# Blur of a padded image on 13 overlapping tiles instead of 9 joined ones, in an eight-core kernel of blur, group norm and mixed max pooling

## What was changed

The blur uses 13 tiles that overlap by 3 columns, each with 5 result columns and all its input in itself, so that one product replaces two. Nine tiles are resident; tiles 9 to 12 are loaded into the places of tiles 0 to 3 when those are used up. The lag tables are moved into the first load of constants. The image comes in six pieces, the last of them behind the first tile. The first tile is blurred ahead of the statistics' product. One pair group follows each of the tiles 3 to 10. The smallest pool is made in 7 chunks for 8, the results lie in two rings of two banks, and the score's steps begin one chunk later on VectorE.

```diff
--- before.py
+++ after.py
...
-XT_CUTS = [0, 17, 33, 49, 57, 65]
+XT_CUTS = [0, 9, 17, 33, 49, 57, 65]
...
-TILE_COLS = -(-(BLUR_COLS + LAG) // TCOL)
-LAST_TILE = (BLUR_COLS + LAG - (TILE_COLS - 1) * TCOL) * IROWS
-AHEAD = TCOL - LAG
-MAT_COLS = (TCOL + LAG) * OROWS
-BANKS = 2 * (TILE_COLS - 1) + 1
-CONV_RING = 4
-
-
-
-CUTS1 = [0, 6, 14, 22, 30, 38, 46, 54, 64]
+OCOLS = TCOL - LAG
+TILE_COLS = BLUR_COLS // OCOLS
+MAT_COLS = OCOLS * OROWS
+XC_RING = 9
+CONV_RING = 2
+
+
+
+CUTS1 = [0, 8, 18, 28, 38, 48, 58, 64]
...
-def bank_of(place):
-
-    return min(2 * (place // TCOL) + 2, BANKS)
+def tiles_of(place):
+
+    return min(place // OCOLS + 1, TILE_COLS)
...
-SHIFT_AFTER = 1
-WOVEN = {2: 1, 3: 1, 4: 1, 5: 2, 6: 1, 7: 2, 8: 1}
+SHIFT_AFTER = 2
+WOVEN = {3: 1, 4: 1, 5: 1, 6: 1, 7: 1, 8: 1, 9: 1, 10: 1}
 SQUARED = {g: 2 for g in range(4, 12)}
 SQUARES_SUMMED = 13
 OWN_SUM_AFTER = (2, 2)
 OWN_STD_AT = 17
 OWN_HID_AFTER = (3, 2)
-SCORE_AFTER = (3, 3)
-LOADS = ["xc0", "xc1", "xc2", "sample", "consts", "xc3", "region0", "xc4", "region1", "xc5", "region2", "xc6", "region3",
-         "xc7", "xc8", "region4", "region5"]
+SCORE_AFTER = (4, 0)
+LOADS = ["xt0", "xt1", "xt2", "xt3", "xt4", "mats", "xc0", "xt5", "xc1", "xc2", "sample", "xc3", "consts", "region0", "xc4",
+         "region1", "xc5", "region2", "xc6", "region3", "xc7", "region4", "xc8", "region5"]
...
-        conv_ps = [bank(f"conv_ps{i}") for i in range(CONV_RING)]
+        conv_ps = [ctx.enter_context(nc.psum_tensor(f"conv_ps{i}", [P, 1024], F32)) for i in range(CONV_RING)]
...
-                    rows = P if i + 1 < TILE_COLS else LAST_TILE
-                    sp.dma_start(blur_in[0:rows, i], own_c[0:rows, i]).then_inc(xc_in[i], 16)
+                    sp.dma_start(blur_in[:, i], own_c[:, i]).then_inc(xc_in[i], 16)
...
-            load("xt0")
-            load("xt1")
-            load("xt2")
             sp.dma_start(cst[:, 0:FIRST_CONST], consts[:, 0:FIRST_CONST]).then_inc(first_in, 16)
-            load("xt3")
-            load("xt4")
-            sp.dma_start(blur_mat[:], blur_mats).then_inc(mats_in, 16)
             for name in LOADS:
                 load(name)
             sp.dma_start(par[:], params).then_inc(params_in, 16)
+            for t in range(XC_RING, TILE_COLS):
+                sp.wait_ge(conv_done, 2 * (t - XC_RING + 1))
+                sp.dma_start(blur_in[:, t - XC_RING], own_c[:, t]).then_inc(xc_in[t], 16)
...
-            pool.wait_ge(consts_in, 16)
...
             def blur(t):
-                last = t + 1 == TILE_COLS
                 pe.wait_ge(xc_in[t], 16)
-                if not last:
-                    pe.wait_ge(xc_in[t + 1], 16)
-                outs = 1 if last else TCOL
                 for r in range(ROW_TILES):
-                    bank_no = 2 * t + (0 if last else r // HALF_TILES)
-                    top = 0 if last else r // HALF_TILES * HALF_ROWS
-                    if r % HALF_TILES == 0 and not (last and r) and bank_no >= CONV_RING:
-                        pe.wait_ge(blurred, bank_no - CONV_RING + 1)
-                    a = r // HALF_TILES * HALF_ROWS + r % HALF_TILES * OROWS
-                    b = min(a + OROWS, (r // HALF_TILES + 1) * HALF_ROWS)
-                    dst = conv_ps[bank_no % CONV_RING][:, 0:outs * (H if last else HALF_ROWS)].rearrange("p (w h) -> p w h", w=outs)
-                    for ahead in range(1 if last else 2):
-                        rows = LAST_TILE if t + ahead + 1 == TILE_COLS else P
-                        first = AHEAD if ahead else 0
-                        for half in range(2):
-                            mine = slice(half * OWN, (half + 1) * OWN)
-                            mats = blur_mat[0:rows, half * MAT_COLS:(half + 1) * MAT_COLS].rearrange("p (o q) -> p o q", q=OROWS)
-                            mat = mats[:, TCOL:TCOL + LAG, 0:b - a] if ahead else mats[:, 0:outs, 0:b - a]
-                            mm = nc.tensor.matmul(dst[mine, first:outs, a - top:b - top], blur_in[0:rows, t + ahead, r, mine], mat,
-                                                  start=(ahead == 0), stop=(ahead == 1 or last))
-                    if r == ROW_TILES - 1 or (r == HALF_TILES - 1 and not last):
+                    if r % HALF_TILES == 0 and t >= CONV_RING:
+                        pe.wait_ge(blurred, 2 * (t - CONV_RING) + r // HALF_TILES + 1)
+                    top = r // HALF_TILES * HALF_ROWS
+                    a = top + r % HALF_TILES * OROWS
+                    b = min(a + OROWS, top + HALF_ROWS)
+                    dst = conv_ps[t % CONV_RING][:, r // HALF_TILES * 512:][:, 0:OCOLS * HALF_ROWS].rearrange("p (w h) -> p w h", w=OCOLS)
+                    for half in range(2):
+                        mine = slice(half * OWN, (half + 1) * OWN)
+                        mats = blur_mat[:, half * MAT_COLS:(half + 1) * MAT_COLS].rearrange("p (o q) -> p o q", q=OROWS)
+                        mm = nc.tensor.matmul(dst[mine, :, a - top:b - top], blur_in[:, t % XC_RING, r, mine], mats[:, :, 0:b - a],
+                                              start=True, stop=True)
+                    if r % HALF_TILES == HALF_TILES - 1:
                         mm.then_inc(conv_done, 1)
...
+            pe.wait_ge(mats_in, 16)
+            blur(0)
             own_mean(0)
             own_mean(1)
-            pe.wait_ge(mats_in, 16)
             done = 0
             for t in range(TILE_COLS):
-                blur(t)
+                if t:
+                    blur(t)
...
-            def add_blur(n):
-                dve.wait_ge(conv_done, n + 1)
-                if n + 1 == BANKS:
-                    mine, mixed = own[:, HALF:HALF + 1], conv_ps[n % CONV_RING][:, 0:H].rearrange("p (w h) -> p w h", w=1)
-                else:
-                    w, h = n // 2 * TCOL, n % 2 * HALF_ROWS
-                    mine, mixed = own[:, w:w + TCOL, h:h + HALF_ROWS], conv_ps[n % CONV_RING][:].rearrange("p (w h) -> p w h", w=TCOL)
-                stt(mine, mixed, own_r[:], mine, ALU.mult, ALU.add).then_inc(blurred, 1)
+            def add_blur(t):
+                for half in range(2):
+                    rows = slice(half * HALF_ROWS, (half + 1) * HALF_ROWS)
+                    mine = own[:, t * OCOLS:(t + 1) * OCOLS, rows]
+                    mixed = conv_ps[t % CONV_RING][:, half * 512:][:, 0:OCOLS * HALF_ROWS].rearrange("p (w h) -> p w h", w=OCOLS)
+                    dve.wait_ge(conv_done, 2 * t + half + 1)
+                    stt(mine, mixed, own_r[:], mine, ALU.mult, ALU.add).then_inc(blurred, 1)
+
+            def take_tile(t):
+                add_blur(t)
+                if t == 0:
+                    own_scales()
+                if t == 1:
+                    dve.wait_ge(sample_in, 16)
+                    reduce(sample_sum[:], sample, AX.X, ALU.add).then_inc(sampled, 1)
...
-            for t in range(TILE_COLS - 1):
-                add_blur(2 * t)
-                add_blur(2 * t + 1)
-                if t == 0:
-                    own_scales()
-                    dve.wait_ge(sample_in, 16)
-                    reduce(sample_sum[:], sample, AX.X, ALU.add).then_inc(sampled, 1)
-                if t + 2 == TILE_COLS:
-                    add_blur(2 * t + 2)
-                if t:
-                    row_pairs(t - 1)
-                column_pairs(t)
-                if t:
-                    rows1(t - 1)
-                columns1(t)
+            tiles = 0
+            for c in range(CHUNKS1):
+                while tiles < tiles_of(CUTS1[c + 1] + 1):
+                    take_tile(tiles)
+                    tiles += 1
+                if c:
+                    row_pairs(c - 1)
+                column_pairs(c)
+                if tiles < TILE_COLS:
+                    take_tile(tiles)
+                    tiles += 1
+                if c:
+                    rows1(c - 1)
+                columns1(c)
...
-    mats = np.zeros((TCOL, IROWS, 2, TCOL + LAG, OROWS), np.float32)
-    for n in range(TCOL + LAG):
-        ahead, o = (0, n) if n < TCOL else (TCOL, n - TCOL + AHEAD)
-        for c in range(TCOL):
-            j = c - o + ahead
-            if 0 <= j < KS:
-                for q in range(OROWS):
-                    mats[c, q:q + KS, 0, n, q] = flipped[:, KS - 1 - j]
-                    mats[c, q:q + KS, 1, n, q] = flipped[:, j]
+    mats = np.zeros((TCOL, IROWS, 2, OCOLS, OROWS), np.float32)
+    for o in range(OCOLS):
+        for j in range(KS):
+            for q in range(OROWS):
+                mats[o + j, q:q + KS, 0, o, q] = flipped[:, KS - 1 - j]
+                mats[o + j, q:q + KS, 1, o, q] = flipped[:, j]
```

More of the change, by code:

```diff
@@ L123 @@
 C_TAPS = C_GROUP + P
-FIRST_CONST = C_TAPS + 2 * KS * KS
+C_LAGC = C_TAPS + 2 * KS * KS
+C_LAGR = C_LAGC + LAGC * NC
+FIRST_CONST = C_LAGR + KS * NR
 C_EYE = FIRST_CONST
@@ L128 @@
 C_TURN = C_EYES + QUAD
-C_LAGC = C_TURN + (BLOCKS - 1) * P
-C_LAGR = C_LAGC + LAGC * NC
-C_THRESH = C_LAGR + KS * NR
+C_THRESH = C_TURN + (BLOCKS - 1) * P
```

(28 more changed lines are left out.)

## What the kernel has to compute

```python
# x: (2, 256, 128, 128) float32
x = x + blur(group_norm(x), kernel4x4)        # 32 groups, wrap padding, depthwise 4x4
x = x + mix(group_norm(x), w1, b1, w2, b2)
# mix: a score for each channel from the channel means (two small layers),
# then frac_b * maxpool_(q+1)(x) + frac_s * maxpool_q(x) + x,
# with the pools of sizes 1, 3, 5, 7, 9, 11, 13 and q chosen by the score
```

## Baseline

| | before |
|---|---|
| median of 3 runs | 203.51 us (201.81 to 203.65) |
| the profiled execution | 202.91 us, span of its slowest core 201.1 us |
| TensorE matmuls busy | 152.5 us (76%) |
| VectorE busy | 156.7 us (78%) |
| ScalarE busy | 68.4 us (34%) |
| DMA packets | 32.39 MB, mean 161 GB/s |
| spans of the cores | 193.6 to 201.1 us, granted TensorE clock 0.898 to 0.830 |

### Its profile

How to read it: one execution, slowest core, us unless ns; L and a number is a source line. 1 busy time by engine, 2 the same in 40 slices (tenths; PEclk the granted TensorE clock), 3 DMA queues, 4 the chain that set the end, 5 groups by cost and what they waited for, 6 DMA issues and landing times.

```text
span 201.1 us, 5718 instructions; the slowest of 8 cores (193.6 to 201.1 us)
## 1 busy us (share of the span) xinstructions
PE 152.5 (76%) x2562; PEld 127.6 (63%) x2562; DVE 156.7 (78%) x163; ACT 68.4 (34%) x143; POOL 30.3 (15%) x82
## 2 busy tenths in 40 slices
PE   0000597976899999999999999970189999998930
PEld 0000596965899789989999999960137778642310
DVE  0458449999995823999999997099999999999810
ACT  2000002222068509999666310000003424142280
POOL 3007768998000000000000000000000000000000
PEclk9999999999699999988888886555558888888875
DMA  5999999999957506687893000000000000005537
GB/s 170 256 288 336 316 345 319 334 311 266 333 194 234 173 10 215 196 299 236 241 313 151 13 0 3 0 0 13 0 3 3 3 16 5 3 2 212 212 130 288
DMA packets 7961, 32.39 MB, mean 161 GB/s; under 512 B 960, under 2 KB 1984, under 8 KB 7168
## 3 DMA queue, kind: packets, MB, share of 16 engines
q1 hardware_dynamic: 5200, 19.50, 29.7%
q10 hardware_dynamic: 2736, 12.52, 19.5%
HBM read 27.50 MB, written 4.19 MB: 158 GB/s over the span
## 4 chain that ended last, share of the span: by engine, by line
PE 65%; DMA 9%; DVE 7%; issue 7%; ACT 6%; SPq 2%; ACTq 1%
PE pair_ps L449 23%; PE conv_ps L435 14%; PE conv_ps L515 9%; DMA low<-in_own_c 9%; PE pair_ps L515 6%; PE pair_ps L487 5%; ACT shift_ps L617 2%; DVE along L768 2%; DVE high L793 2%; PE conv_ps L558 2%; ACT own L658 2%; PE pair_ps L558 1%; PE shift_ps L515 1%; PE small_ps L515 1%; ACT high L606 1%
## 5 line engine op out<-in xcount | busy, mean ns | idle before, releaser
L449 PE MATMUL pair_ps<-high 128*64 128x154 f32 x512 | 41.4, 326 | 2.5 <-issue 2.5
L449 PEld LDWEIGHTS pair_ps<-high 128*64 128x64 f32 x512 | 39.2, 152 | 3.1 <-issue 2.8
L435 PE MATMUL conv_ps<-blur_mat,low 128*64 128x104 f32 (+6 forms) x680 | 31.6, 246 | 2.9 <-issue 2.8
L435 PEld LDWEIGHTS conv_ps<-blur_mat,low 128*64 128x64 f32 (+1 forms) x680 | 29.4, 144 | 5.3 <-issue 3.6
L768 DVE TENSOR_TENSOR along<-low 128x2048 f32<-128x2048 f32 x12 | 27.5, 2290 | 0.7
L793 DVE TENSOR_TENSOR low<-along 128x2048 f32<-128x2048 f32 x12 | 27.4, 2285 | 0.0
L606 ACT ACTIVATE high<-high,neg_shift 128x1024 f32<-128x1024 f32 x16 | 19.0, 1187 | 15.6 <-DMA high<-in_groups_x 15.5
L710 DVE SCALAR_TENSOR_TENSOR own<-conv_ps,own_r,own 128x512 f32<-128x512 f32 (+1 forms) x17 | 11.9, 720 | 13.8 <-PE conv_ps L435 13.8
L449 PE MATMUL pair_ps<-low,high 128*64 128x154 f32 x256 | 20.0, 314 | 0.3 <-ACT pairs L611 0.3
L449 PEld LDWEIGHTS pair_ps<-low,high 128*64 128x64 f32 x256 | 18.4, 145 | 0.9 <-ACT high L606 0.8
L686 DVE BATCH_NORM_STATS2 bn<-own 128x6 f32<-128x512 f32 x16 | 10.0, 681 | 10.0 <-DMA own<-in_own_t 10.0
(11 more groups left out here) (172 smaller groups left out, 261.1 us busy)
## 6 DMA issues: line engine op xcount, KB each, us to landing
high<-in_groups_x ACTq DMA_DIRECT2D x12, 665.0 KB, 5.5
low<-in_own_c SPq DMA_DIRECT2D x8, 640.0 KB, 20.4
low<-in_groups_x ACTq DMA_DIRECT2D x6, 665.0 KB, 6.2
out<-own SPq DMA_DIRECT2D x3, 1024.0 KB, 4.1
high<-in_groups_x SPq DMA_DIRECT2D x4, 665.0 KB, 26.4
own<-in_own_t SPq DMA_DIRECT2D x2, 1024.0 KB, 11.9
low<-in_groups_x SPq DMA_DIRECT2D x2, 665.0 KB, 21.2
own<-in_own_t SPq DMA_DIRECT2D x1, 1088.0 KB, 7.2
```

The costliest lines, as they stand in the source:

```text
L435: mm = nc.tensor.matmul(dst[mine, first:outs, a - top:b - top], blur_in[0:rows, t + ahead, r, mine], mat, start=(ahead == 0), stop=(ahead ...
L449: mm = nc.tensor.matmul(dst[mine], packed[g % PACKS][:, n * PATCH:(n + 1) * PATCH], region[g % TILES][:, r:r + NR, c:c + NC], start=(turn ...
```

## On the chip

New time over old: 1.0089, so slower.

| | before | after |
|---|---|---|
| median of 10 runs | 203.28 us | 204.97 us (204.46 to 205.69) |
| ratio, 95% interval | 1 | 1.0089 (1.0068 to 1.011) |
| profiled execution, span of its slowest core | 202.91 us, 201.1 us | 204.81 us, 203.0 us |
| spans of the cores | 193.6 to 201.1 us | 198.6 to 203.0 us |
| granted TensorE clock of the cores | 0.830 to 0.898 | 0.792 to 0.826 |

The account below looks back on a forecast made before the run. Transfers were taken to bound the blur: the 7.5 us saved goes to waiting, TensorE's lag of some 4 us plus a group cancels against what it regains, pair groups end near 118 us, total 202.5 us; range 196.5 to 208 us.

Parts of the forecast that it names:

- The step that added up the transfers: Blur loads: 22.9 MB until tile 12, the 8.2 MB left after 50 us ending at 75 to 78 us.
- the 7.5 us forecast: Blur products on TensorE: 160 of 680 instructions removed, so the blur costs 7.5 us less, all spent waiting for transfers.
- where the kernel before stood: End of the blur before the change: 72.75 us, with 9 pair groups done.
- some 4 us plus a group: TensorE at the blur's end, about 77 us with 8 groups done: that far behind the kernel before.
- the give-back: TensorE regains part of its lag by a longer full clock and overtaking tiles; cancels the lag to within a microsecond.
- The other part of the give-back: Tiles may overtake regions in the load queues, which puts the blur's end nearer 70 us.
- the forecast end of the pair groups: TensorE's last pair group: near 118 us, against 119.2 us before.
- not on the path: VectorE: 26 smaller pieces for 17 cost it a microsecond or so, without bearing on the total.

Follow-up runs that it names:

- two variants with all loads: Changed kernel with the score's steps one chunk earlier on VectorE, 202.25 us; changed kernel with blur products of the even row tiles issued twice, 202.34 us.
- the four kernels: Changed kernel with: tiles 9 to 12 not loaded, 197.85 us; even row tiles' products twice, 202.34 us; both edits, 200.38 us; score's steps one chunk earlier, 202.25 us.

## Afterwards

### Why the prediction was wrong in its direction

**The main cause.** The change took 9.4 us of products off TensorE (31.6 to 22.2 us busy), and the time did not fall, because the last blur tile cannot be worked on before its data lands: 3 MB more must come in, the last tile lands at 74.7 us, and the blur ends at 77.2 us where it ended at 78.4 us before. From 22 us to the blur's end TensorE was idle for 13.1 us in place of 6.1 us. All that follows, five more pools on VectorE and sixteen pair groups on TensorE, starts from there. With the 2.6 MB of late tiles not loaded, on a second chip, the blur ended at 70.8 to 73.3 us, and the kernel took 197.85 us, where two variants with all loads took 202.25 and 202.34 us. With half of the blur's products issued twice, 8 us more of them, the blur's end moved by less than 2 us (77.5 to 79.2 us in the mean). The 1.2 us won at the blur's end were then lost behind it, as told below, and the kernel came out 0.9% slower.

**What held.** The step that added up the transfers (22.9 MB until the last tile, at 287 to 333 GB/s, so landed at 75 to 78 us, blur over at 77 us with eight groups done) came out at 74.7 and 77.2 us; 23.5 MB had moved by 76 us. That the time saved on products would be spent waiting is what the trace shows: 7.1 us more of idle time, with 9.4 us saved in place of the 7.5 us forecast. A row that bears on the rate: 322 to 335 GB/s in every window from 22 to 70 us. The Trainium skill, HBM Reference, Specifications, states about 358 GB/s for each core when both cores of a pair stream; the measured rate is 6 to 10% below that.

**The step that failed first: where the kernel before stood.** The prediction put the end of its blur at 72.75 us with nine groups done. That moment was only the start of two woven groups; the one-column last tile came after them and ended at 78.4 us, with eight groups done. The forecast loss of "some 4 us plus a group" was therefore none: the blur ended 1.2 us earlier with as many groups done. Put right by itself, this step would have moved the forecast further to faster, away from what was measured.

**The step that failed second: the give-back.** TensorE "waited more and so should hold the full clock longer" is the wrong way round. After the wait for the last tile its products took 2.42 us, those of the tiles before it 1.33 to 1.38 us, and the pair group behind them 3.71 us where 2.31 us is usual: 1.1 and 1.4 us lost on the path. In the windows with the longest waits the mean clock was 0.66 and 0.67. TensorE's timeline after the change:

```profile
54.57 4.38 PE L437 MATMUL pair_ps<-high 128*64 128x154 f32 x32 [3.77 <-ACT pairs L601]
71.20 1.38 PE L423 MATMUL conv_ps<-blur_mat,low 128*64 128x65 f32 x40 [1.59 <-DMA low<-in_own_c]
74.76 2.42 PE L423 MATMUL conv_ps<-blur_mat,low 128*64 128x65 f32 x40 [2.18 <-DMA low<-in_own_c]
```

The Trainium skill, TensorE: Matmul & The Clock Gate, Part 1, says that the throttled state is the default and that activity releases it. The trace agrees: behind the idle stretches of 3.77 and 2.18 us the granted clock was 0.50, the 1.2 GHz level, and it came back to 1.00, the 2.4 GHz level, while TensorE worked on. Not every stall cost clock: behind the one of 1.59 us the tile took its usual 1.38 us. Nor did the pair phase get a better clock: the ten groups from 93.7 us took 25.43 us in both kernels' slowest cores, at 0.81. The other part of the give-back, tiles that overtake regions and a blur that ends nearer 70 us, did not come either: it ended at 74.6 to 79.0 us on the eight cores. A loss that was not there and a gain that was not there nearly cancelled, and so the forecast end of the pair groups, 118 us, came near the 119.1 us measured by luck.

**The step that was left out: VectorE.** It was called not on the path. Before the change it idled 5.9 us for the weighting (TensorE's products that weight the pair sums) on the slowest core and 0.4 to 6.6 us on all. The change put 1.9 us more behind the last tile (8.1 for 6.2 us) and 4.5 us of pool work ahead of the score, and the slack was gone: after it, VectorE was the later of the two on five of eight cores, and 1.3 us early on the three others. The score's first step, VectorE's first operation on the weighting's result, stood at 122.3 to 130.5 us before and came at 127.4 to 131.8 us after. On another chip VectorE was the later one on all eight. There, taking two operations out from behind the last tile made the kernel 1.7 us faster (199.67 to 197.98 us), while halving the pair products of the last ten groups changed it by 0.2 us (to 199.50 us). And in five kernels on two other chips (the changed one, and it without the late loads, with half of the blur's products issued twice, with both of these edits, and with half the pair products in the last ten groups) the time from the last piece of the blur on VectorE to the end was 117.5 to 120.7 us on all 40 cores, although TensorE's last pair group ended anywhere from 107.4 to 119.2 us.

**The sum as it came out**, on the slowest cores of the two profiled executions: from the last piece of the blur on VectorE to the end 122.3 us before (78.8 to 201.1 us) and 125.2 us after (77.8 to 203.0 us); 1.0 us won ahead of it, 2.9 us lost behind. VectorE's extra 1.9 us up to the second pool counts on the cores on which VectorE is the later engine. On these two slowest cores TensorE was later, by 5.9 and 1.3 us. There the 1.2 us won at the blur's end is lost again by the end of the last pair group, which comes at 119.2 and 119.1 us (40.8 us behind the blur before, 41.9 us after; the group at the lower clock, 3.71 us for 2.31 us, is of that size). Then the weighting products took 10.7 us before and 11.6 us after, at granted clocks of 0.60 and 0.54, and what stands behind them 1.1 us more.

**What stays open.** In the one profiled execution before, the cores 0, 1, 4 and 5 were granted 1.0 in the pair phase and spanned 193.6 to 197.7 us, the cores 2, 3, 6 and 7 got 0.81 and spanned 198.9 to 201.1 us; after, all eight got 0.81 and all spanned 198.6 us or more. The pair phase alone does not make the difference: on the other chip, from 95 to 107 us, the changed kernel also had 0.81 on all eight cores and yet spanned 195.2 to 198.1 us. The difference lies behind the score, where TensorE adds the weighted pools. The stretch from 17 us behind the score's first step to 15 us before the end, on the slowest core of the changed kernel, first on the chip where it lost, then on the chip where it gained (from, to and length; busy by engine; at the end the clock, DMA share and GB/s):

```profile
148.31:188.00 39.69, 39.02 (x916) 24.62 (x888) 37.44 (x21) 12.78 (x24) 0.00 (x0) 0.78 0.09 31
148.16:183.10 34.94, 34.27 (x900) 20.58 (x872) 34.33 (x17) 11.68 (x22) 0.00 (x0) 0.93 0.10 36
```

From the score's first step to the end the one took 70.6 to 72.2 us, core by core, the other 65.8 to 68.1 us, at clocks in this stretch of 0.78 to 0.80 and of 0.93 to 0.97. With the high clock, pool work moved ahead of the score is missing behind it and little is lost; with the low one TensorE's products last as long as before (70.6 to 71.9 us before the change), so a score that begins later would end the kernel later; that last step is argued from these rows, and no run on that chip tests it. Why the grant differed isn't shown, and no trace of the kernel before was taken on the other chip; so it stays open in part why the same change measured 1.0089 on one chip and 0.9953 on the other.

### What to carry to other kernels

Before trading transfers for products, add up the bytes that must land before the last consumer, at the rate of the full windows: if that sum lies past the present end of the stage, fewer products buy little, and a stall can also cost clock on the work behind it (2.5 us behind one of 2.2 us here). Take the end of a stage from the last instruction of it, in the engine's own timeline, not from the chain's longest piece: a tiny last tile behind woven work can be what the next engine starts from. Then look at what is queued behind that last arrival on each engine that waits for it, and keep out whatever does not need it: that was worth 1.7 us here. And time a change of under 1% on more than one chip, as its sign differed between two here.

### What the runs showed of the hardware

The granted clock has a level of 0.81 beside 1.0 and 0.5, and it is not always shared by a die. The same stretch of the kernel before, from 90 to 110 us, on core 0:

```profile
90.00:110.00 20.00, 19.71 (x292) 19.42 (x290) 19.57 (x11) 15.94 (x33) 0.00 (x0) 1.00 0.71 224
```

and on core 3 of the same die:

```profile
90.00:110.00 20.00, 19.74 (x246) 19.14 (x244) 19.68 (x10) 14.82 (x33) 0.00 (x0) 0.81 0.75 239
```

Both are busy throughout; one issues 292 matmuls and the other 246, and 246 is 0.84 of 292. The Trainium skill, TensorE: Matmul & The Clock Gate, Part 1, describes a peak-current limiter that takes a whole die to 13/16 of the clock once three of its cores run dense matmuls. 13/16 is the 0.81 seen; but here all four cores of each die ran the same dense products and only two of them were held back, so on that point the measurement decides against the page. On the second chip, with the same products from 95 to 107 us, none of eight cores was held back in any of the four kernels (1.00 on all).

Halving the last groups' products did not raise the clock's mean over the span: it was 0.836 to 0.869 there and 0.845 to 0.870 in the changed kernel on the same chip. Where few gaps were left, from 107 to 115 us, it did on most cores: five of eight had 0.93 to 1.00 there, and 0.81 to 0.87 with all the products.
